# W_cv's product by token tiles, LN moments by aggregation, and W_O's product behind the third LN's turn

## What was changed

w_cv's product gets a second bank (bank 3 of the stream), so that each tile of 128 tokens signals when it is done, and VectorE works gate, residual and LN statistics tile by tile. All LN moments come from one `bn_aggr` a tile in place of seven or eight small operations on two columns. On TensorE, W_O's product of the next group moves from between the two values products to behind the transposes of the third LN. On VectorE, its residual sum (`enter`) moves from ahead of `channel_end` to behind `quotient`. In `first`, two copies of weights move back in ScalarE's list.

```diff
@@ -1044,14 +1044,14 @@
 TRING = 4
 
 TUSES = ([("O", 0), ("Z1", 0), ("X", 0), ("X", 1), ("X", 2), ("Y", 0), ("Z2", 0), ("CR", 0)]
-         + [("CK", i) for i in range(NHP)] + [("CV", 0), ("Z3", 0)]
+         + [("CK", i) for i in range(NHP)] + [("CV", 0), ("CV", 1), ("Z3", 0)]
          + [("FC", i) for i in range(NHP)] + [("FP", 0)])
 TKINDS = ["O", "Z1", "X", "Y", "Z2", "CR", "CK", "CV", "Z3", "FC", "FP"]
 TCOUNT = {k: sum(u[0] == k for u in TUSES) for k in TKINDS}
 
 
 TBANKS = {
-    3: [("O", 0), ("X", 1), ("CR", 0), ("CK", 3)],
+    3: [("O", 0), ("X", 1), ("CR", 0), ("CK", 3), ("CV", 1)],
     1: [("Z1", 0), ("Y", 0), ("CK", 1), ("Z3", 0), ("FC", 2)],
     2: [("X", 0), ("Z2", 0), ("CK", 2), ("FC", 0), ("FC", 3)],
     0: [("X", 2), ("CK", 0), ("CV", 0), ("FC", 1), ("FP", 0)],
@@ -1096,7 +1096,7 @@
 
         x1, y, z, y2, xy, x2, res = (both(n, [P, GTT, D]) for n in ("x1", "y", "z", "y2", "xy", "x2", "res"))
         stats = both("tstats", [P, GTT, 6])
-        mv = both("tmv", [P, 7, GTT])
+        mv = both("tmv", [P, GTT, 2])
         veps = both("tveps", [P, GTT])
         rstd = both("trstd", [P, GTT])
         rn = both("rn", [P, 4, GTT])
@@ -1144,7 +1144,7 @@
             sems(n) for n in ("ln_stat", "ln_aggr", "ln_eps", "ln_rstd", "ln_out"))
         shifted, mixed, wkv, exps, squared, summed, stored = (
             sems(n) for n in ("shifted", "mixed", "wkv", "exps", "squared", "xy_in", "stored"))
-        NLN, NWKV, NEXP, NAG = 3, 22, 4, 6
+        NLN, NWKV, NEXP = 3, 23, 4
 
         def bank(s, kind, j=0):
             return ps[TRING * s + tail_bank(kind, j)]
@@ -1215,7 +1215,7 @@
                     r = rn[s]
                     base = 4 * g
                     pool.wait_ge(ln_rstd[s], NLN * g + 1)
-                    pool.tensor_tensor(r[:, 0, :], mv[s][:, 6, :], rstd[s][:], ALU.mult).then_inc(again[s], 1)
+                    pool.tensor_tensor(r[:, 0, :], mv[s][:, :, 1], rstd[s][:], ALU.mult).then_inc(again[s], 1)
                     pool.wait_ge(again[s], base + 1)
                     pool.tensor_tensor(r[:, 1, :], r[:, 0, :], rstd[s][:], ALU.mult).then_inc(again[s], 1)
                     pool.wait_ge(again[s], base + 2)
@@ -1347,12 +1347,12 @@
                     high_weights(3, 8)
                     keys(s, g)
                     exp_pair(s, g, 4)
-                    keep_turned(4)
                     log(s, g)
                     values(s, g)
-                    keep_turned(5)
+                    keep_turned(4)
                     exp_pair(s, g, 11)
                     before_weight(s, g)
+                    keep_turned(5)
                     gates(s, g)
                     entry(1, 0)
                     keep_turned(6)
@@ -1399,33 +1399,27 @@
                     dve.wait_ge(full[s][kind], TCOUNT[kind] * g + j + 1)
                     return bank(s, kind, j)
 
+                def statistics(s, n, src):
+                    dve.bn_stats(stats[s][:, n, :], src[:, n, :]).then_inc(ln_stat[s], 1)
+
+                def aggregated(s, g, k):
+
+                    dve.wait_ge(ln_stat[s], (NLN * g + k + 1) * GTT)
+                    for n in range(GTT):
+                        dve.bn_aggr(mv[s][:, n, :], stats[s][:, n, :]).then_inc(ln_aggr[s], 1)
+                    dve.wait_ge(ln_aggr[s], (NLN * g + k + 1) * GTT)
+                    dve.tensor_scalar(veps[s][:], mv[s][:, :, 1], EPS, None, ALU.add).then_inc(ln_eps[s], 1)
+
                 def deviation(s, g, k, src):
-
-                    m = mv[s]
                     for n in range(GTT):
-                        dve.bn_stats(stats[s][:, n, :], src[:, n, :]).then_inc(ln_stat[s], 1)
-                    dve.wait_ge(ln_stat[s], (NLN * g + k + 1) * GTT)
-
-                    even, odd = stats[s][:, :, 1:3], stats[s][:, :, 4:6]
-                    dve.tensor_tensor(m[:, 0, :], even[:, :, 0], odd[:, :, 0], ALU.add).then_inc(ln_aggr[s], 1)
-                    dve.tensor_tensor(m[:, 1, :], even[:, :, 0], odd[:, :, 0], ALU.subtract).then_inc(ln_aggr[s], 1)
-                    dve.tensor_tensor(m[:, 2, :], even[:, :, 1], odd[:, :, 1], ALU.add).then_inc(ln_aggr[s], 1)
-                    dve.wait_ge(ln_aggr[s], (NLN * g + k) * NAG + 3)
-                    dve.tensor_scalar(m[:, 3, :], m[:, 0, :], 0.5, None, ALU.mult).then_inc(ln_aggr[s], 1)
-                    dve.tensor_tensor(m[:, 4, :], m[:, 1, :], m[:, 1, :], ALU.mult).then_inc(ln_aggr[s], 1)
-                    dve.wait_ge(ln_aggr[s], (NLN * g + k) * NAG + 5)
-                    dve.scalar_tensor_tensor(m[:, 5, :], m[:, 4, :], D / 4.0, m[:, 2, :],
-                                             ALU.mult, ALU.add).then_inc(ln_aggr[s], 1)
-                    dve.wait_ge(ln_aggr[s], (NLN * g + k) * NAG + 6)
-                    if k == 0:
-                        dve.tensor_scalar(m[:, 6, :], m[:, 5, :], 1.0 / D, None, ALU.mult).then_inc(y_out[s], 1)
-                    dve.tensor_scalar(veps[s][:], m[:, 5, :], 1.0 / D, EPS, ALU.mult, ALU.add).then_inc(ln_eps[s], 1)
+                        statistics(s, n, src)
+                    aggregated(s, g, k)
 
                 def scaled(s, g, k, src, dst, done):
 
                     dve.wait_ge(ln_rstd[s], NLN * g + k + 1)
                     for n in range(GTT):
-                        dve.tensor_scalar(dst[:, n, :], src[:, n, :], mv[s][:, 3, n:n + 1], rstd[s][:, n:n + 1],
+                        dve.tensor_scalar(dst[:, n, :], src[:, n, :], mv[s][:, n, 0:1], rstd[s][:, n:n + 1],
                                           ALU.subtract, ALU.mult).then_inc(done, 1)
 
                 def enter(s, g):
@@ -1442,7 +1436,7 @@
 
                 def enter_end(s, g, after):
 
-                    dve.wait_ge(y_out[s], 3 * g + 3)
+                    dve.wait_ge(y_out[s], GTT * g + GTT)
                     if after:
                         dve.wait_ge(full[s]["Z3"], g)
                     dve.wait_ge(again[s], 4 * g + 4)
@@ -1567,13 +1561,18 @@
                 def channel_out(s, g):
 
                     dve.wait_ge(free[s]["CR"], g + 1)
-                    dve.scalar_tensor_tensor(crs[s], cr[s], 1.0, in_two(take(s, g, "CV")),
-                                             ALU.add, ALU.mult).then_inc(free[s]["CV"], 1)
-                    dve.wait_ge(free[s]["CV"], g + 1)
-                    dve.wait_ge(summed[s], g + 1)
-                    dve.scalar_tensor_tensor(x2[s][:], crs[s], 0.5, xy[s][:], ALU.mult, ALU.add).then_inc(wkv[s], 1)
-                    did(s, g, 22)
-                    deviation(s, g, 2, x2[s])
+                    for n in range(GTT):
+                        b = take(s, g, "CV", n)
+                        dve.scalar_tensor_tensor(crs[s][:, n, :], cr[s][:, n, :], 1.0, b[:, D * n:D * n + D],
+                                                 ALU.add, ALU.mult).then_inc(free[s]["CV"], 1)
+                        dve.wait_ge(free[s]["CV"], GTT * g + n + 1)
+                        if n == 0:
+                            dve.wait_ge(summed[s], g + 1)
+                        dve.scalar_tensor_tensor(x2[s][:, n, :], crs[s][:, n, :], 0.5, xy[s][:, n, :],
+                                                 ALU.mult, ALU.add).then_inc(wkv[s], 1)
+                        did(s, g, 22 + n)
+                        statistics(s, n, x2[s])
+                    aggregated(s, g, 2)
 
                 def channel_end(s, g):
                     scaled(s, g, 2, x2[s], z[s], ln_out[s])
@@ -1652,14 +1651,13 @@
                     log_before(x, gx)
                     value_differences(x, gx)
                     channel_out(y, gy)
-                    if more:
-                        enter(y, gy + 1)
                     channel_end(y, gy)
                     value_steps(x, gx)
                     value_sum(x, gx)
                     low_part(y, gy, 2)
                     quotient(x, gx)
                     if more:
+                        enter(y, gy + 1)
                         enter_deviation(y, gy + 1)
                     middle(x, gx)
                     if more:
@@ -1794,8 +1792,9 @@
 
                 def channel_values(s, g, between=lambda: None):
 
-                    b = give(s, g, "CV")
+
                     for n in range(GTT):
+                        b = give(s, g, "CV", n)
                         for c in range(NHC):
                             if n == 0 and c % 2 == 0:
                                 pe.wait_ge(squared[s], 2 * NHP * g + c // 2 + 1)
@@ -1803,7 +1802,7 @@
                                              start=(c == 0), stop=(c == NHC - 1))
                             if n == 0 and c == 1:
                                 between()
-                    last.then_inc(full[s]["CV"], 1)
+                        last.then_inc(full[s]["CV"], 1)
 
                 def feed_in(s, g):
 
@@ -1897,10 +1896,10 @@
                     channel_keys(y, gy, 2)
                     channel_values(y, gy, lambda: channel_keys(y, gy, 3))
                     values(x, gx, 1)
```

(4 more changed lines are left out.)

## The computation

```python
x = x + xattn(layernorm(x), ctx)                    # W_O is the last product of xattn
h = _ln(x, ln1_w, ln1_b)                            # layernorm(x) before, ln1 on top
k, v, r = Wk @ mix(h), Wv @ mix(h), sigmoid(Wr @ mix(h))
x = x + r * _wkv(time_first, k, v)                  # a recurrence over time
h2 = _ln(x, ln2_w, ln2_b)
kc = jnp.einsum('btc,oc->bto', xxx2, Wck)           # 256 -> 1024
rc = jax.nn.sigmoid(jnp.einsum('btc,oc->bto', xxx2, Wcr))
vv = jnp.einsum('bth,ch->btc', relu(kc) ** 2, Wcv)  # 1024 -> 256
x = x + rc * vv
x = x + ffn(layernorm(x))                           # 256 -> 1024 -> relu^2 -> 256
```

## Where the time went without the edit

| | |
|---|---|
| median of 3 runs | 1558.59 us (1557.97 to 1560.35) |
| the profiled execution | 1558.25 us, its span 1556.4 us |
| PE busy | 1484.0 us (95%) |
| DVE busy | 1075.8 us (69%) |
| ACT busy | 989.3 us (64%) |
| one pair of the tail, from period to period | 35.7 us |
| PE busy from 1400 to 1440 us | 38.56 of 40 us |

### Its profile

One profiled execution on the slowest core, in us unless ns is written; L12 is line 12 of the kernel. 1 busy time (PEld: TensorE's weight loads), 2 busy tenths in 40 slices (PEclk: granted clock), 3 DMA queues, 4 the chain that ended last, 5 costly groups with the idle time before them and its releaser, 6 DMA issues. The chain is left out here.

```text
span 1556.4 us, 54992 instructions
## 1 busy us (share of the span) xinstructions
PE 1484.0 (95%) x23996; PEld 1112.2 (71%) x23996; DVE 1075.8 (69%) x2202; ACT 989.3 (64%) x1741; POOL 277.1 (18%) x225
## 2 busy tenths in 40 slices
PE   6889999999999999999999999999999769999997
PEld 4457777777777777777777777777767548788776
DVE  6566666666666666666666666666688877777761
ACT  4456767666666666667676666666665556556552
POOL 2521122211111111111222111111110201111110
PEclk9999999999999999999999999999999979999999
DMA  7444444444444444444444445444333100000000
GB/s 227 142 128 116 121 120 124 119 112 122 125 129 110 111 110 118 120 119 123 119 118 122 112 119 144 111 111 111 102 97 87 63 1 8 8 8 8 8 8 14
DMA packets 85071, 150.75 MB, mean 97 GB/s; under 512 B 42048, under 2 KB 50512, under 8 KB 84832
## 3 DMA queue, kind: packets, MB, share of 16 engines
q1 hardware_dynamic: 83712, 146.65, 35.3%
q10 hardware_dynamic: 1120, 0.59, 0.1%
HBM read 64.29 MB, written 4.19 MB: 44 GB/s over the span
## 5 line engine op out<-in xcount | busy, mean ns | idle before, releaser
L790 DVE TENSOR_REDUCE mx<-ring 128x1 f32<-128x512 f32 x768 | 492.7, 684 | 168.4 <-PE ring L949 166.6
L754 ACT ACTIVATE PR<-sc 128x512 f32<-128x512 f32 (+1 forms) x832 | 451.5, 597 | 155.8 <-PE sc L977 147.6
L183 DVE SCALAR_TENSOR_TENSOR Kl<-ring,bk_c,Kh 128x512 f16<-128x512 f32 x240 | 152.0, 634 | 171.5 <-ACT Kh L178 171.1
L977 PEld LDWEIGHTS sc<-QS,KS 128*128 128x128 f16 (+1 forms) x3328 | 216.1, 99 | 73.1 <-ACT PR L754 2.4
L977 PE MATMUL sc<-QS,KS 128*128 128x128 f16 (+1 forms) x3328 | 255.5, 219 | 2.4 <-ACT PR L754 1.5
L949 PE MATMUL ring<-KS,QS 96*128 96x512 f16 x768 | 235.4, 382 | 2.9 <-DVE mx L790 2.7
L993 PE MATMUL out_ps<-PR,V 128*32 128x64 f32 x13312 | 232.9, 221 | 1.1 <-ACT PR L754 1.1
L178 ACT ACTIVATE Kh<-ring,bk_c 128x512 f16<-128x512 f32 x240 | 139.7, 595 | 132.7 <-PE ring L156 132.7
L993 PEld LDWEIGHTS out_ps<-PR,V 128*32 128x32 f32 x13312 | 196.5, 110 | 36.9 <-issue 23.0
L691 POOL TENSOR_TENSOR split<-ctx_w,split 128x1024 f16<-128x1024 f32 (+1 forms) x60 | 102.7, 1711 | 424.2 <-ACT split L717 412.4
L190 ACT COPY V<-ring 128x512 f32<-128x512 f32 (+1 forms) x217 | 120.6, 556 | 89.5 <-PE ring L171 89.5
(11 more groups left out here) (237 smaller groups left out, 2054.0 us busy)
## 6 DMA issues: line engine op xcount, KB each, us to landing
KS<-Kh SPq DMA_DIRECT2D x512, 100.1 KB, 2.5
ctx_w<-in_ctx_T SPq DMA_DIRECT2D x31, 1601.0 KB, 7.5
KS<-Kl SPq DMA_DIRECT2D x256, 100.1 KB, 2.9
QS<-q_rows SPq DMA_DIRECT2D x192, 16.0 KB, 1.9
xN<-in_x SPq DMA_DIRECT2D x4, 512.0 KB, 9.3
out_dram<-res SPq DMA_DIRECT2D x8, 256.0 KB, 2.1
ctx_w<-in_ctx_T SPq DMA_DIRECT2D x3, 512.0 KB, 5.8
q_rows<-qh SPq DMA_DIRECT2D x2, 512.0 KB, 2.6
```

Of the source, the lines that this page charges most:

```text
L183: return dve.scalar_tensor_tensor(Kl[:, o, w], bank[:, 0:GW[g]], bk_c[:, o:o + 1], Kh[:, o, w], ALU.add, ALU.subtract)
L754: act.activation(PR[p_buf(b, t)][0:m, 512 * (j % 2):512 * (j % 2) + 512], sc[j % SC][0:m, :], ACT.Exp).then_inc(exped, 1)
L790: dve.tensor_reduce(mx[:, p, g:g + 1], bank[:, :], AX.X, ALU.max).then_inc(out_ring["B"], 1)
L977: last = pe.matmul(sc[j % SC][0:r, P * i:P * i + P], KS[b.par][:, p, P * t:P * t + r], QS[b.n % 3][:, p, :], start=True, stop=True)
```

## Expected

The prediction took TensorE to bound a steady pair, idling twice (0.72 us for z, 0.68 us for xh). Its terms, 5.3 - 1.3 - 1.1 = +2.9 us, gave 1561.3 us, range 1558.3 to 1564.0.

## On the chip

About level: a run takes 0.41% more time than it did.

The changed kernel takes 1565.75 us (median of six runs, 1565.01 to 1567.27) against 1558.35 us for the kernel before on the same chip: 7.4 us more, a ratio of 1.0041 with a 95% interval of 1.0027 to 1.0054 (the two medians divided give 1.0047, inside the interval). The profiled execution spans 1563.2 us, 6.8 us more than before.

What follows compares the result with a forecast made beforehand.

Steps and rivals of the forecast that it cites:

- z stays where it is although w_cv's product is signalled by tiles: Third LN in each pair: z comes no earlier, since VectorE's list, not w_cv's first tile, sets when the gate starts.
- Both terms: Third LN on VectorE: four half-size operations cost about 0.4 us more than two whole ones; aggregation gives about 0.5 back.
- TensorE then waits 2.43 us for z, as in the last pair of the kernel before: Before the third LN's transposes: without W_O's product ahead, the wait is what the last pair showed, 2.43 us.
- The feed-forward block's first product (feed_in) starts 0.65 + 1.73 us after z: Behind the third LN in a pair: feed_in starts 0.65 + 1.73 us after z, where it started 1.4 us after.
- 0.9 us a pair, +5.3 us: Six pairs: feed_in starts some 0.9 us later in each, adding 5.3 us to the kernel.
- The start gains 1.1 us by the shorter moments: Start and middle LN of the first group: the shorter chain of moments on the path saves about 1.1 us.
- The end gains 1.3 us by working the first tile under the second one's product: Kernel's end: first tile worked under the second's product, so about 1.3 of 3.2 us from gate to veps goes.
- A shorter wait at the end might keep the clock: Feed-forward product at the end: 16 matmuls might keep the clock, giving up to 2.7 us; held less likely than not.
- The sum: Whole kernel: 5.3 us lost in the pairs, less 1.3 at the end and 1.1 at the start, makes +2.9 us.

## Review

### Why the prediction was wrong

The main cause of the slower kernel is TensorE's clock. W_O's product was moved behind TensorE's wait for z, the output of the third LN; the move itself lengthened that wait from 0.72 to 2.31 us, and in five of six pairs the granted clock fell from 2.4 to 1.2 GHz behind that wait, so that the product took about 3.5 us instead of 1.89. That costs 1.67 us in each of the five and 8.4 us in all, more than the kernel's whole loss of 7.4 us. Computing the same product once more inside the wait, 10 us of added matmuls in all, brought the kernel back from 1565.75 to 1559.15 us (from a ratio of 1.0041 to one of 0.9996, each against the kernel before on the same chip), with the clock at its upper level in those six pairs. With the product ahead of the transposes again and all else as in the change, the kernel took 1555.04 us.

That an array left idle is clocked down to half and is released by activity is what the Trainium skill states in "TensorE: Matmul & The Clock Gate", Part 1: The HAM clock gate. The traces agree: the granted clock was 0.56 behind the wait and 1.00 with the wait filled.

Point by point:

- **z stays where it is although w_cv's product is signalled by tiles: right.** VectorE's list is what holds it back, not TensorE: w_cv's whole product was done 0.26 us before VectorE began on its first tile. From the gate (the first operation on w_cv's product) to veps (the variance plus epsilon, the last of the LN's moments) VectorE took 3.06 us where it took 3.20 before. Both terms held: the four half-size operations cost 0.37 us more than two whole ones, and the shorter moments gave 0.5 us (2.69 us with them alone). The residual sum, whose sources lie in SBUF, took 0.69 us on 512 elements and takes 0.42 on 256, so 0.15 us or so is paid once per operation (2 x 0.42 - 0.69). That a tile cut in many pays a fixed latency for each piece is what the Trainium skill says in "VectorE: DVE Perf Modes", the section on the TRN2 errata; these rows agree.
- **TensorE then waits 2.43 us for z, as in the last pair of the kernel before: near,** it was 2.31.
- **The feed-forward block's first product (feed_in) starts 0.65 + 1.73 us after z, the transposes and W_O's product being between: this step failed.** It took W_O's product at the duration of before, at the full clock. Measured in five of six pairs were 3.8 to 3.9 us from the start of the transposes, since the product took 3.5; in the one pair at the full clock it was 2.23 us. The prediction did speak of the lower clock, but only at the end of the kernel, where the wait was 4.9 us. It read the length of the new wait from the last pair of the kernel before, where 2.43 us happened to leave the clock up, and did not ask what such a wait does to the work behind it. One wait that passed is no proof for six others: after the change even that last pair's own wait, 2.30 us, was followed by the lower clock, and its 16 matmuls took 2.97 us instead of 1.92.
- **0.9 us a pair, +5.3 us: too much, if the clock is left out.** In the one pair of the changed kernel that kept its clock the period was 0.21 us longer than before. The step from transposes to feed_in did grow, from 1.34 to 2.23 us, so by 0.89. (The prediction's own terms, 0.65 + 1.73 - 1.4, make 0.98 and not 0.9, and 5.9 us in six pairs in place of 5.3; that the measured step is 0.89 is luck.) But 0.68 us came back between feed_in and the next pair's transposes, 33.71 us where it was 34.39. Inside a pair the prediction had counted the shorter moments in the third LN alone, and had TensorE idle twice. It also waited a third time, between the two halves of the feed-forward block's last product, where eight transposes took 1.30 us in place of 1.04, and the shorter moments end that. With the moments alone a pair took 0.96 us less.
- **The start gains 1.1 us by the shorter moments: too much, and the number came out by luck.** Everything up to the first pair's transposes gave 1.08 us, but 0.81 us of that was there before the tail began and isn't the change's. From the tail's first product on it was 64.10 us against 64.37, and with the aggregated moments alone 64.41. The clock moves in this stretch as well (a mean granted 0.80 from 1223 to 1290 us after the change, 0.82 with the moments alone, 0.85 before) and may have taken the gain back; that was not tested.
- **The end gains 1.3 us by working the first tile under the second one's product: the step is near, the total is not made of it alone.** The wait for z at the end fell by 1.45 us, from 4.93 to 3.48. The whole stretch behind the seventh transposes gave 1.73 us: 1.45 us from that wait and 0.9 from the clock behind it (next point), less 1.25 us that the clock took in the last pair (0.86 and 2.97 us for transposes and product instead of 0.66 and 1.92). Some 0.6 us are left, among them a wait of 0.29 us for z between the halves of the last pair's last product, which is gone.
- **A shorter wait at the end might keep the clock: in part.** Behind 3.48 us of wait the transposes ran in 0.66 us instead of 1.11, the 16 matmuls behind them still took 3.46 us, and from these transposes to the end it was 18.9 us instead of 19.9: 0.9 us of the up to 2.7 that the prediction held possible.

The sum was 2.9 us. By what was measured it is 1.3 (six pairs at the full clock) + 8.4 (the clock in five) - 1.1 (up to the first pair's transposes) - 1.7 (behind the seventh) = 6.9 us, 6.8 before rounding, which is the difference of the profiled spans.

### What to carry to other kernels

Where TensorE's clock falls behind a wait, as here, the wait is priced by its length and by what runs behind it: work taken out of a wait and put behind it can cost twice, once uncovered and once at half speed. Short work that fills a wait ahead of a product should stay there, even if it could cover a smaller wait later. And parts of a change are best timed one by one: here the aggregated moments alone gave a ratio of 0.9936 (1551.27 us). With the rest of the change except the place of W_O's product it was 1555.04 us, and with W_O's product behind the transposes as well 1565.75 us.

### What the runs showed of the hardware

- The same wait, in the same place of the same program, does not always have the same effect. In the changed kernel 2.31 us left the clock up in the first pair and brought it down in the next five; with the two moves alone on the old kernel 2.44 us left it up twice and brought it down four times. What tips it was not settled by these runs.
- The last pair has no W_O product, in the kernel before, the changed one and the four variants between them alike. In the kernel before its wait of 2.43 us did nothing, and 16 matmuls behind it took 1.92 us; waits of 2.44, 2.31 and 2.30 us in the others brought the clock down (the same matmuls took 2.97 to 3.60 us). The shortest that did was 1.92 us, with the aggregated moments alone: the 16 matmuls took 2.78 us, and the granted clock from the transposes on was 0.70. Of the waits for z in the pairs, those of 0.72 us and less never did.
- Two `bn_aggr` on six statistics each take 0.25 us together, and with the sum for veps 0.45 us from the first one's start, where the seven small operations took 0.97 us.
